# Moving a one-element flag instruction within VectorE's order in the first batch of a transformer block

### What does this kernel compute?

```python
q, k, v = (heads(embedded @ W.T + b) for W, b in ((Wq, bq), (Wk, bk), (Wv, bv)))   # 16 heads of 16
p = jax.nn.softmax(q @ k.T / sqrt(512), axis=-1) * triu(ones)
x = embedded + p @ v
out = (x - mu) * rsqrt(var + eps) * gamma + beta          # first norm
x = layernorm(embedded + out)                              # second norm
h = silu(x @ w1.T * s1) * (x @ w2.T * s2)                  # 256 -> 1024
h = gelu(h @ h1.T * s3); h = gelu(h @ h2.T * s4)           # 1024 -> 1024
x = layernorm(x + h @ w3.T * s5)                           # 1024 -> 256
```

### What does the change do?

In batch 0, VectorE's wait for the sum of lost bits and its flag instruction stand between the first and the second norm of token tile 2 (g is 2) instead of at the head of token tile 3.

```diff
@@ attention(b, first, last), VectorE @@
                 for g in range(NQUAD):
-                    if first and g == 3:
-                        dve.wait_ge(lost_all_summed, 1)
-                        nc.vector.tensor_scalar(FLAG[:], PS[0:1, 7, 0:1], 0.0, None, ALU.not_equal).then_inc(flag_set, 1)
                     s = QT * (g + 1) + LAG
                     beside = g < NQUAD - 1
                     if first and g == 0:
@@
                     take_z(b, g)
                     first_norm(b, g, last and g == NQUAD - 1, s + 1 if beside else None)
+                    if first and g == 2:
+                        dve.wait_ge(lost_all_summed, 1)
+                        nc.vector.tensor_scalar(FLAG[:], PS[0:1, 7, 0:1], 0.0, None, ALU.not_equal).then_inc(flag_set, 1)
                     second_norm(b, g, s + 2 if beside and s + 2 < STEPS else None)
```

### What did one profiled run look like?

How to read it: one execution, slowest core, us unless ns; L and a number is a source line. 1 busy time by engine, 2 the same in 40 slices (tenths; PEclk the granted TensorE clock), 3 DMA queues, 4 the chain that set the end, 5 groups by cost and what they waited for, 6 DMA issues and landing times.

```text
span 1189.8 us, 18400 instructions
## 1 busy us (share of the span) xinstructions
PE 1153.0 (97%) x7321; PEld 811.4 (68%) x7321; DVE 784.8 (66%) x1276; ACT 492.8 (41%) x660; POOL 402.9 (34%) x373
## 2 busy tenths in 40 slices
PE   6598999999999999999999999999999999999997
PEld 3254777667785677757777577866778577775886
DVE  5976774778737786377755777377873777648513
ACT  3465312762138511575116631276213851156311
POOL 1343423144222523226231442314422262222432
PEclk8579999999999999999999999999999999999999
DMA  8970332422224312333234133242222432232000
GB/s 294 346 208 30 122 93 64 108 87 91 73 55 109 142 55 56 89 75 142 72 91 104 58 112 86 55 108 96 83 73 55 109 142 71 52 64 69 1 1 18
DMA packets 44955, 111.71 MB, mean 94 GB/s; under 512 B 8001, under 2 KB 19649, under 8 KB 44865
## 3 DMA queue, kind: packets, MB, share of 16 engines
q1 hardware_dynamic: 40016, 98.01, 29.1%
q10 hardware_dynamic: 4848, 12.47, 3.0%
HBM read 88.95 MB, written 21.50 MB: 93 GB/s over the span
## 4 chain that ended last, share of the span: by engine, by line
PE 92%; DVE 4%; DMA 2%; ACT 1%; issue 1%; POOL 0%; SPq 0%; POOLq 0%; ACTq 0%
PE PS L1244 54%; PE PS L1156 11%; PE PS L1180 7%; PE PS L1120 6%; PE PS L1063 5%; PE PS L1187 3%; PE PS L1193 2%; PE PS L1080 2%; DVE neg_max L784 2%; DMA stacks<-qk_rows 1%; ACT probsT L678 1%; PE PS L1209 1%; PE PS L1128 1%; PE PS L1350 1%; DMA wq<-wqT_dram 0%
## 5 line engine op out<-in xcount | busy, mean ns | idle before, releaser
L777 DVE TENSOR_REDUCE neg_max<-PS 128x3 f32<-128x1536 f32 (+1 forms) x168 | 256.9, 1574 | 61.9 <-PE PS L1120 61.9
L540 POOL TENSOR_TENSOR hidA_lo<-hidA_full,hidA_hi 128x512 fp32r<-128x512 f32 x128 | 174.0, 1359 | 225.0 <-DVE hidA_hi L1024 180.5
L678 ACT ACTIVATE probsT<-PS 128x1024 f32<-128x1024 f32 x192 | 184.7, 1023 | 55.6 <-PE PS L1156 51.6
L1244 PE MATMUL PS<-hidA_hi,g 128*128 128x512 f32 x512 | 205.5, 401 | 0.4 <-POOL hidA_lo L540 0.4
L1244 PE MATMUL PS<-hidC_hi,g 128*128 128x512 f32 x512 | 203.0, 397 | 0.0
L1244 PE MATMUL PS<-hidA_lo,g 128*128 128x512 f32 x512 | 199.9, 390 | 0.0
L1244 PE MATMUL PS<-hidC_lo,g 128*128 128x512 f32 x512 | 199.7, 390 | 0.0
L540 POOL TENSOR_TENSOR hidC_lo<-hidC_full,hidC_hi 128x512 fp32r<-128x512 f32 x64 | 82.2, 1285 | 202.1 <-DVE hidC_hi L1024 202.1
L1156 PE MATMUL PS<-stacks 66*128 66x512 f32 x512 | 147.4, 418 | 0.5
L699 ACT ACTIVATE hidC_full<-PS,scales 128x512 f32<-128x512 f32 x64 | 44.2, 690 | 243.1 <-PE PS L1244 243.1
L699 ACT ACTIVATE hidA_full<-PS,scales 128x512 f32<-128x512 f32 x64 | 44.1, 689 | 218.6 <-PE PS L1244 218.6
(11 more groups left out here) (131 smaller groups left out, 1659.3 us busy)
## 6 DMA issues: line engine op xcount, KB each, us to landing
stacks<-qk_rows SPq DMA_DIRECT2D x124, 256.0 KB
stacks<-qk_rows SPq DMA_DIRECT2D x246, 128.0 KB
qk_rows<-qk_hi SPq DMA_DIRECT2D x16, 512.0 KB, 2.6
qk_rows<-qk_lo SPq DMA_DIRECT2D x16, 512.0 KB, 3.0
xT_sb<-xT_dram SPq DMA_DIRECT2D x8, 512.0 KB, 4.2
g_raw<-h1T_dram ACTq DMA_DIRECT2D x4, 1024.0 KB, 12.4
g_raw<-h2T_dram ACTq DMA_DIRECT2D x4, 1024.0 KB, 16.1
x_tok<-x_dram SPq DMA_DIRECT2D x8, 512.0 KB, 5.1
```

The costliest lines, as they stand in the source:

```text
L540: nc.gpsimd.tensor_tensor(lo[:, m, :], full[:, m, :], hi[:, m, :], ALU.subtract).then_inc(lo_done, 1)
L678: nc.scalar.activation(probs(s)[:, 2 * pair:2 * pair + 2, :], PS[:, bank:bank + 2, :], ACT.Exp, scale=SCALE).then_inc(exp_done, 1)
L777: ins = nc.vector.tensor_reduce(NEGM[:, half, at:at + hi - lo], PS[:, bank:bank + hi - lo, :], AX.X, ALU.max, negate=True)
L1244: ins = nc.tensor.matmul(out, d if swapped else w, w if swapped else d, start=(k == 0 and part == 0), stop=(k == kts - 1 and part == 1))
```

### What were the times without the change?

| | before |
|---|---|
| time, median of 3 runs | 1192.71 us (1192.52 to 1193.14) |
| the profiled execution's own time | 1191.62 us |
| span of the profile | 1189.8 us |
| TensorE (PE) busy | 1153.0 us, 97% |
| VectorE (DVE) busy | 784.8 us, 66% |
| ScalarE (ACT) busy | 492.8 us, 41% |
| GpSimd (POOL) busy | 402.9 us, 34% |
| share of TensorE in the chain that ended last | 92% |
| TensorE busy in the stretch 104.60 to 107.00 us | 0.04 us of 2.40 |
| granted TensorE clock from 76.5 to 300 us | 1.00 |

### Faster or slower?

Run time stayed within half a per cent, down by 0.3%.

The changed kernel takes 1189.74 us (median of 5 runs, 1186.64 to 1190.12), the kernel before 1192.52 us in the same comparison: the ratio is 0.997, with a 95% interval of 0.9956 to 0.9985. By the medians that is 2.8 us less, by the ratio 3.6; the interval runs from 1.8 to 5.2 us less (1192.52 x 0.0015 and x 0.0044). The span of the profiled execution fell by 3.0 us, from 1189.8 to 1186.8.

What follows compares the result with a forecast made beforehand. The prediction took TensorE to set the pace where the change acts, idle 2.36 us for VectorE's flag. Its only term was 1.84 us of earlier flag: 1192.71 - 1.84 = 1190.9 us, range 1190.2 to 1192.3 us.

Steps and rivals of the forecast that it cites:

- the flag waits for its place in VectorE's order and not for data: VectorE, token tile 2: flag could start at about 104.1 instead of 105.94 us, 1.84 us earlier.
- the flag's 0.14 us ahead of the second norm: VectorE, tile 2: the price, hidden by 3.31 us idle before the last head group, of which some 1.4 us stay.
- The chain behind the wait: TensorE: last projection, branch (1.42 us of issue, unchanged) and transposes follow in a chain, so the whole rest shifts.
- The slower way: Following batch: earlier stores and loads meet other transfers, 9.5 us stack wait grows 4.75, about 1195.6 us; chance of slower 0.04.
- the earlier resumption: TensorE behind the flag: resumes at about 105.15 instead of 106.99 us, with the 0.89 us of load and issue unchanged.
- the sum: Whole kernel: 1192.71 - 1.84 = 1190.9 us, 0.15% less; chance 0.81 for within 0.2%, 0.15 for faster by over 0.2%.

Runs made afterwards that it cites:

- eight traces: One trace per kernel run: the kernel before and the changed kernel twice each, and four edits of the kernel before once each; no common time.
- a second comparison: The changed kernel, unedited, timed once more against the kernel before: 1189.46 us (12 runs), ratio 0.9973 (0.9963 to 0.9983).

### Why was the prediction right in its mechanism and short in its size?

**The main cause.** The kernel got faster because TensorE's wait for the flag of inexact weights in batch 0 shrank from 2.36 to 0.41 us. VectorE writes the flag some 1.95 us sooner, counted from the start of TensorE's last products ahead of the wait; TensorE loads it sooner and its branch begins 1.95 us sooner (2.77 instead of 4.72 us). From those products' start to the first feed-forward product it took 15.90 us before and 13.89 us after, with the granted clock at 1.00 throughout in both. All behind that shifts along: from there to the end it is 1070.1 to 1070.6 us in eight traces, whatever the stretch before it took.

**That the flag waits for its place in VectorE's order and not for data: right.** The sum that it tests was there long before in both kernels (TensorE's product at 102.30 us and the flag at 105.94 us before; 101.44 and 103.16 us after). With the flag half of the way, behind the second norm's statistics, the wait was 1.27 us and the kernel, by the ratio, 1.7 us faster (ratio 0.9986, 0.9976 to 0.9995). With four needless additions ahead of the flag the wait was 4.76 us and the kernel, by the ratio, 3.1 us slower (1.0026, 1.0013 to 1.0039).

**That the flag's 0.14 us ahead of the second norm lie off the path: right.** VectorE's idle time ahead of the last head group went from 3.31 to 1.42 us; some 1.4 us had been forecast. The flag didn't even push the second norm back: it starts 0.52 us after the start of the first norm's last instruction in both kernels.

**The chain behind the wait, last projection, branch of 1.42 us, transposes: right that it shifts, but read too shortly.** The 1.42 us are only the idle rest of a branch that holds TensorE's sequencer for 3.41 us. The transposes follow its end by 0.16 to 0.17 us in eight traces, and the last of the projections ends while it still runs. The branch isn't unchanged from one execution to the next either: it took 3.35 to 3.93 us.

**The slower way, by which earlier stores and loads of the next batch meet other transfers: it didn't come.** TensorE's wait for stacks was 9.2 us instead of 9.5 before, and not half as much again.

**The size: mis-sized.** The forecast was 1.84 us less, 1190.9 us, 0.15%, with a range down to 1190.2 us. Measured were 1189.74 us and, in a second comparison, 1189.46 us against 1192.58 (ratio 0.9973, 0.9963 to 0.9983): 2.8 and 3.1 us less by the medians, 0.23 to 0.26%. By the means it is 2.7 and 2.6 us less. The step that failed is the sum: it took the earlier resumption, 1.84 us, for all that the wait costs, and put what the clock does behind the wait at nothing without a reason. Four things are to be put beside it.

- The resumption itself came 1.95 us sooner, since the flag doesn't wait for the end of the norm's last instruction, behind which it was put: it started 0.08 us before that row ended.
- The sum had no term for TensorE's clock. The one trace that it was read from shows 1.00 before, in and behind the wait. In a second trace of the same kernel the clock fell to half (1.2 GHz) behind the wait of 2.37 us: the branch began 0.68 us later, and the stretch took 16.76 us, 0.86 more.
- The sum took the branch as unchanged, but it took 0.18 us longer in that second trace, which is the rest of the 0.86. The changed kernel's two traces, both with the clock at 1.00, have stretches of 13.89 and 14.29 us, by a branch of 3.35 and of 3.75 us. Against 15.90 us, where the clock held, they are 2.01 and 1.61 us shorter, against 16.76 us, where it fell, 2.87 and 2.47.
- The range, 1190.2 to 1192.3 us, is narrower than the scatter. The three times at hand lay between 1192.52 and 1193.14 us, and the profiled execution beside them took 1191.62; 35 runs of the same kernel in one later comparison lay between 1189.64 and 1195.6 us.

The Trainium skill, in TensorE: Matmul & The Clock Gate, Part 1, says that the activity monitor behind that clock runs freely, without a start that is tied to the kernel's, so that the moment of a change of clock varies from run to run. The traces agree that the moment varies: the kernel before shows the fall in one of two, and the changed kernel a rise of the clock in batch 0's attention before 72 us in one execution and after 76 us in the other. What sets the moment no run here shows.

**What stays open.** How often the clock falls in the kernel before, and in the changed kernel, isn't settled: two traces of each are too few. With eight idle products in the wait the clock held there, but fell behind the branch, and the time (ratio 0.9993, 0.998 to 1.0005) fits a gain of 0.9 us as well as none. That the medians lie 0.8 to 1.1 us, and the means 0.6 to 0.7, beyond the 2.0 us of the stretch at full clock may be falls that the change removes, or chance: the changed kernel's twelve later times lie in two groups some 2 us apart, and its median falls in the lower one. The lower ends of the two intervals, 1.8 and 2.0 us, allow the wait alone. So the 2.0 us are shown, and the cause of the excess stays open. Scatter of the start can't be blamed on the change: the stretch began between 102.67 and 106.34 us in eight traces whose instructions up to there are the same.

### What carries over to other kernels?

A flag that an engine waits for belongs behind the first instruction at which its data is there, not behind the unit of work it happens to follow. What it saves is read from the waiting engine's idle time. Here a wait shorter by 1.95 us made the stretch 2.01 us shorter, one shorter by 1.09 us 0.85, the difference being the branch's spread. Even the changed kernel writes its flag about 1.5 us after the sum is there (101.6 and 103.16 us) and TensorE still waits 0.41 us; an earlier place was not tried. To that idle time add what the clock may lose behind it, and read it from more than one trace: a single one shows one of two outcomes. Where a branch hangs on the flag, moving the wait alone to a later place on TensorE doesn't free the path: with the load put behind the last projection the wait vanished, the gap at the branch grew from 1.42 to 3.06 us, and only 0.97 us of the stretch was won.

### What did the runs show of the hardware?

- The compare-and-branch on TensorE's sequencer took 3.35 to 3.93 us in eight executions, and by that spread alone the changed kernel's stretch differed by 0.4 us between two executions (3352 ns and 13.89 us, 3747 ns and 14.29 us). Queued products hide a part of it: the gap that is left was 0.40 to 3.06 us.
- While the branch lasts, each of the eight traces has just one packet on a DMA queue of the kind "instruction", of 16 KB. In the changed kernel's two traces, in the windows 105.4 to 108.8 and 108.0 to 111.8 us (queue, kind: packets, MB, share of 16 engines):

```profile
q8 instruction: 1, 0.02, 1.7%
```

```profile
q8 instruction: 1, 0.02, 2.1%
```

That is 0.92 and 1.30 us for the packet, and the branch took 3.35 and 3.75 us. In all eight the branch ends 1.4 us behind the packet's end; the packet starts 1.0 us behind the branch's start, but 1.6 us in the longest branch, of 3.93 us. So the spread of the branch is that of this packet's start and length. The Trainium skill, in Runtime: NRT & Kernel Launch, Instruction fetch mechanics, says that a taken branch out of the prefetched code has to fetch its target first; the packets agree.

- A wait of 2.4 us was followed by a granted clock of 1.00 in one execution and of 0.56 over the next 3.85 us in another. With a wait of 4.76 us the clock was at 0.50 from 109.70 us on, before the wait had ended.
- In the one trace with a fall behind the flag's wait, it cost less than the products' own slowing: the products from the wait to the gap at the branch took 5.02 us instead of 3.39, 1.63 more, but the branch began only 0.68 us later. The rest ran beside the branch.
